# TensorE adds the shared row and four of eight weighted expert rows by f32 products with diagonal matrices; the roots are taken for two tiles at once

## The chip, the cores and the metric

The kernel runs on all eight cores of one Trainium2 chip. Each core takes one batch row of 2048 tokens with 1024 features, and the cores exchange nothing. The metric is the device time of the slowest core in microseconds.

## What is computed

One layer: an attention-like block (norm, four projections, a scan over the tokens, an output projection), then a mixture of 32 experts with the best 8 of them for each token, then a last layer norm and a residual. Only the end of it matters here:

```
gathered = jnp.take_along_axis(outs_t, topk_idx[:, :, None], axis=1)
final = (gathered * topk_w[:, :, None]).sum(1)
shared = _mlp(residuals, shared_gate, shared_up, shared_down)
return final.reshape(orig_shape) + shared
...
x = x + _layernorm(_L0_ffn_ref(_layernorm(x, axis=-1), ...), axis=-1)
```

For each token the output rows of its 8 experts are weighted and summed, the row of the shared expert is added, the sum is normalised over its 1024 features, and the layer's input `x` is added.

## The kernel before

The kernel is one program of blocks, one after another on every engine: `norm`, `proj`, a block for attention's end with routing and the shared expert, `experts` and `combine`. All engines meet between two blocks. There is no scheduler: each engine's order is written out by hand, and semaphores join the engines. The change is in `combine` alone (L1184 to L1261).

What comes in: `y_d` in HBM holds the output rows of the experts for 160 slots of 128 tokens in f32. `posu` says for each token and each of its 8 choices which row of `y_d` is its own, `w8` holds the 8 weights, `sh_d` in HBM the rows of the shared expert, and `arena` in SBUF the residual. `cz_a` is a correction for each token that goes into the bias. `identf` is the 128x128 unit matrix in f32, which the block before uses for transposes.

`combine` works through 16 tiles (`NTOK`) of 128 tokens by 1024 features. For tile i:

- GpSimd (POOL) issues 8 indirect gathers of 128 rows of 4 KB each into `gy[i % 2][k]` (L1208). There are two sets of buffers, so from tile 2 on it first waits for `f_acc`, the end of the sum of tile i-2.
- SyncE (SP) loads the shared rows into `shi[i % 2]` (L1216) and stores finished tiles (L1219, L1222).
- VectorE (DVE) adds the eight weighted rows to `shi` in place, one scalar_tensor_tensor for each (L1246). Each waits for the one before. Then come the statistics (L1252, L1254, L1255), the inverse root in `rsqrt` (L90 to L105: a bit trick and three Newton steps, each operation on 128x1 values), the scale and the bias in `fr` (L1258, L1259), and the residual of the tile before (`residual`, L1239).
- ScalarE (ACT) applies scale and bias and writes `ot[i % 2]` (L1232).
- TensorE (PE) has nothing to do in this block.

Of the kernel before, what the change touches and what calls it, by code (L numbers as in the profile page):

```python
# [15 lines left out]
DM = 1024  # L16
# [6 lines left out]
NTOK = 16  # L23
TOPK = 8
# [20 lines left out]
def build():  # L45
    nc = bass.Bass("TRN2", target_bir_lowering=False)
# [26 lines left out]
    out_v = out_d.rearrange("(p i) d -> p i d", i=NTOK)  # L73
# [3 lines left out]
    def sem(name):  # L77
        return nc.alloc_semaphore(name)

    def sb(stack, name, shape, dt):  # L80
        return stack.enter_context(nc.sbuf_tensor(name, shape, dt))


    s_dv = sem("s_dv")
    dv = Count()

    def own(v, ins):

        ins.then_inc(s_dv, 1)
        v.wait_ge(s_dv, dv.up())  # L90

    def rsqrt(v, out, var, scr, eps=LN_EPS):

        ve, y, u = scr[0], scr[1], scr[2]
        own(v, v.tensor_scalar(ve, var, eps, None, ALU.add))  # L95
        own(v, v.tensor_scalar(u.bitcast(U32), ve.bitcast(U32), 1, None, ALU.logical_shift_right))  # L96
        own(v, v.tensor_scalar(y.bitcast(U32), u.bitcast(U32), -1.0, float(0x5f3759df), ALU.mult, ALU.add))  # L97
        for c in (1.0, 4.0, 256.0):
            if var.shape[1] == 1:
                own(v, v.scalar_tensor_tensor(u, ve, y, y, ALU.mult, ALU.mult))  # L100
# [11 lines left out]
    identf = sb(es, "identf", [128, 128], F32)  # L112
# [10 lines left out]
    cz_a = sb(es, "cz_a", [128, NTOK], F32)  # L123
    w8 = sb(es, "w8", [128, NTOK, TOPK], F32)
# [8 lines left out]
    rs2 = [rs_sc[:, 4 * i:4 * i + 2] for i in range(3)]  # L133
    rs1 = [rs_sc[:, 4 * i:4 * i + 1] for i in range(3)]
# [40 lines left out]
    with ExitStack() as s0:  # L175
# [19 lines left out]
        with nc.Block("norm", no_gpsimd_drain=True) as block:  # L195
            @block.gpsimd
            def _(g):
                g.iota(io1[:, :], [[1, 128]], channel_multiplier=0, allow_small_or_imprecise_dtypes=True).then_inc(s_io, 1)
                g.iota(io2[:, :], [[0, 128]], channel_multiplier=1, allow_small_or_imprecise_dtypes=True).then_inc(s_io, 1)
                g.memset(zeros[:, :], 0).then_inc(s_zero, 1)  # L200
                load_wpj(g, 0)
                g.iota(io32[:, :], [[1, NE]], channel_multiplier=0, allow_small_or_imprecise_dtypes=True).then_inc(s_io, 1)
                g.iota(it160[:, :], [[1, SLOTS]], channel_multiplier=0, allow_small_or_imprecise_dtypes=True).then_inc(s_io, 1)
                g.iota(j128[:, :], [[128, 16]], channel_multiplier=0, allow_small_or_imprecise_dtypes=True).then_inc(s_io, 1)
                g.iota(pcol[:, :], [[0, 1]], channel_multiplier=1, allow_small_or_imprecise_dtypes=True).then_inc(s_io, 1)
                g.iota(tokid[:, :], [[1, NTOK]], channel_multiplier=NTOK).then_inc(s_io, 1)
                stage_expert(g, 0)
                load_wpj(g, 1)
                stage_expert(g, 1)
# [973 lines left out]

    f_g = [sem("f_g0"), sem("f_g1")]  # L1184
    f_sh = [sem("f_sh0"), sem("f_sh1")]
    f_acc = sem("f_acc")
    f_c = sem("f_c")
    f_o = sem("f_o")
    f_fin = sem("f_fin")
    f_st = [sem("f_st0"), sem("f_st1")]  # L1190

    with ExitStack() as s4:
        gy = [[sb(s4, f"gy{i}_{k}", [128, DM], F32) for k in range(TOPK)] for i in range(2)]
        shi = [sb(s4, f"shi{i}", [128, DM], F32) for i in range(2)]
        ot = [sb(s4, f"ot{i}", [128, DM], F32) for i in range(2)]
        fst = sb(s4, "fst", [128, 12], F32)
        fmv = sb(s4, "fmv", [128, 2], F32)
        fr = [sb(s4, f"fr{i}", [128, 2], F32) for i in range(2)]

        with nc.Block("combine", no_gpsimd_drain=True) as block:  # L1200
            @block.gpsimd
            def _(g):
                for i in range(NTOK):
                    if i >= 2:
                        g.wait_ge(f_acc, i - 1)
                    for k in range(TOPK):
                        n = i * TOPK + k
                        g.indirect_dma_start(gy[i % 2][k][:, :], None, y_d,  # L1208
                                             bass.IndirectOffsetOnAxis(ap=posu[:, n:n + 1], axis=0)).then_inc(f_g[i % 2], 16)

            @block.sync
            def _(y):
                for i in range(NTOK):
                    if i >= 2:
                        y.wait_ge(f_o, i - 1)
                    y.dma_start(shi[i % 2][:, :], sh_v[:, i, :]).then_inc(f_sh[i % 2], 16)  # L1216
                    if i >= 2:
                        y.wait_ge(f_fin, i - 1)
                        y.dma_start(out_v[:, i - 2, :], ot[i % 2][:, :]).then_inc(f_st[i % 2], 16)  # L1219
                for i in range(NTOK - 2, NTOK):  # L1220
                    y.wait_ge(f_fin, i + 1)
                    y.dma_start(out_v[:, i, :], ot[i % 2][:, :]).then_inc(f_st[i % 2], 16)  # L1222
                y.wait_ge(f_st[0], 16 * NTOK // 2)
                y.wait_ge(f_st[1], 16 * NTOK // 2)

            @block.scalar
            def _(s):
                for i in range(NTOK):
                    s.wait_ge(f_c, i + 1)
                    if i >= 2:  # L1230
                        s.wait_ge(f_st[i % 2], 16 * (i // 2))
                    s.activation(ot[i % 2][:, :], shi[i % 2][:, :], AF.Identity, bias=fr[i % 2][:, 1:2],  # L1232
                                 scale=fr[i % 2][:, 0:1]).then_inc(f_o, 1)

            @block.vector
            def _(v):
                def residual(i):
                    v.wait_ge(f_o, i + 1)
                    v.tensor_tensor(ot[i % 2][:, :], ot[i % 2][:, :], arena[:, i, :], ALU.add).then_inc(f_fin, 1)  # L1239

                for i in range(NTOK):
                    acc = shi[i % 2]
                    v.wait_ge(f_sh[i % 2], 16 * (i // 2 + 1))
                    v.wait_ge(f_g[i % 2], 16 * TOPK * (i // 2 + 1))
                    for k in range(TOPK):
                        step = v.scalar_tensor_tensor(acc[:, :], gy[i % 2][k][:, :], w8[:, i, k:k + 1], acc[:, :],  # L1246
                                                      ALU.mult, ALU.add)
                        if k < TOPK - 1:
                            own(v, step)
                    step.then_inc(f_acc, 1)  # L1250
                    v.wait_ge(f_acc, i + 1)
                    v.bn_stats(fst[:, 0:6], acc[:, 0:512]).then_inc(s_dv, 1)  # L1252
                    dv.up()
                    own(v, v.bn_stats(fst[:, 6:12], acc[:, 512:1024]))  # L1254
                    own(v, v.bn_aggr(fmv[:, :], fst[:, :]))  # L1255
                    f = fr[i % 2]
                    rsqrt(v, f[:, 0:1], fmv[:, 1:2], rs1)
                    own(v, v.tensor_scalar(f[:, 1:2], fmv[:, 0:1], f[:, 0:1], None, ALU.mult))  # L1258
                    v.tensor_tensor(f[:, 1:2], cz_a[:, i:i + 1], f[:, 1:2], ALU.subtract).then_inc(f_c, 1)  # L1259
                    if i:  # L1260
                        residual(i - 1)  # L1261
                residual(NTOK - 1)

    es.close()
# [43 lines left out]
```

## Time and profile before

| | |
|---|---|
| median of three runs | 2986.02 us (2861.27 to 3014.27) |
| the profiled execution: its own time | 2845.67 us |
| its span on the slowest core (core 7) | 2843.9 us |
| spans of the other cores | 2743.3 to 2816.2 us |
| busy share of the span: PE, DVE, ACT, POOL | 65%, 40%, 23%, 28% |
| `combine` on core 7, first gather to the end | 2545.9 to 2843.9 us, 298.0 us |

The times before and below are of one execution, on its slowest core; the median is of three others. Shares of busy time over the whole span are averages over blocks with different limits, so what `combine` is limited by is read from windows and rows of that block.

### The profile page before, as it was taken

Reading aid. Unit: us, or ns where it says so; the run is one execution under the profiler, and the core shown is the slowest. Engines: PE = TensorE matmul, PEld = TensorE weight load, DVE = VectorE, ACT = ScalarE, POOL = GpSimd, SP = SyncE. Lnnn points to the kernel's source line nnn. Section 1 sums busy time; section 2 is a strip of 40 time slices with the busy share of each in tenths; the row PEclk is TensorE's granted clock in tenths of the full one; section 3 lists DMA queues with packets and bytes.
Section 4 is the critical chain, followed back from the end, with each engine's and each line's share of the span. In section 5 each row is a group of like instructions: output and inputs, shape, how many; then the busy total and the mean of one; then the engine's idle time right before and its main releaser. Section 6 shows DMA issues by size and latency. Waiting matters only on the chain. (4 is left out here: it accounts for less than half of the span.)

```text
span 2843.9 us, 31325 instructions; the slowest of 8 cores (2743.3 to 2843.9 us)
## 1 busy us (share of the span) xinstructions
PE 1847.9 (65%) x9903; PEld 926.3 (33%) x9903; DVE 1126.8 (40%) x2052; ACT 658.7 (23%) x858; POOL 796.5 (28%) x864
## 2 busy tenths in 40 slices
PE   1399985885823324312995899999899999970000
PEld 0144432332412214100442445545454555530000
DVE  5356652453713206600221223222232333328888
ACT  4722221120100012000221233333233333320000
POOL 0000000002000000575003345544354554534542
PEclk9999997997956555655997999999999999985555
DMA  9599999999999990066316786876766867848996
GB/s 188 81 119 119 122 124 132 121 119 124 178 123 114 123 125 30 13 77 85 83 64 209 236 274 196 281 271 191 250 211 177 270 181 223 264 142 296 305 299 220
DMA packets 125683, 480.71 MB, mean 169 GB/s; under 512 B 52020, under 2 KB 52276, under 8 KB 109654
## 3 DMA queue, kind: packets, MB, share of 16 engines
q0 software_dynamic: 88896, 344.18, 62.5%
q1 hardware_dynamic: 36630, 134.54, 13.1%
q8 instruction: 86, 1.41, 0.2%
q14 instruction: 71, 0.58, 0.1%
HBM read 897.80 MB, written 205.67 MB: 388 GB/s over the span
## 5 line engine op out<-in xcount | busy, mean ns | idle before, releaser
L346 PE MATMUL pj<-xn_fm,wpj 128*128 128x512 bf16 x2048 | 460.7, 389 | 64.9 <-DMA wpj<-wpj 58.3
L1177 DVE TENSOR_TENSOR hb<-sg,pu 128x512 bf16<-128x512 f32 x160 | 110.0, 688 | 652.2 <-ACT sg L1152 652.2
L1092 PE MATMUL pg<-wgu_sb,xT 128*128 128x512 bf16 x1280 | 315.8, 391 | 51.7 <-DMA wgu_sb<-wgu_st,widx 41.2
L346 PEld LDWEIGHTS pj<-xn_fm,wpj 128*128 128x128 bf16 x2048 | 204.0, 100 | 321.3 <-issue 91.7
L1094 PE MATMUL pu<-wgu_sb,xT 128*128 128x512 bf16 x1280 | 307.4, 384 | 0.0
L1115 PE MATMUL pyd<-wdn_sb,hT 128*128 128x512 bf16 x1280 | 302.4, 379 | 1.4 <-DVE hT L1163 1.0
L535 POOL DMA_INDIRECT ids_d<-tokid,lnT x128 | 126.3, 987 | 529.4 <-DVE posu L943 487.3
L1043 POOL DMA_INDIRECT wgu_sb<-wgu_st,widx x160 | 159.4, 996 | 363.8 <-PE pu L1094 360.6
L1036 POOL DMA_INDIRECT xg<-ln_d,ids_sb x160 | 155.4, 972 | 229.7 <-issue 229.7
L1152 ACT ACTIVATE sg<-pg 128x512 f32<-128x512 f32 x160 | 95.6, 597 | 501.7 <-PE pu L1094 493.8
L1051 POOL DMA_INDIRECT wdn_sb<-wdn_st,widx x160 | 159.3, 996 | 116.1 <-PE pxt L1082 94.0
L1208 POOL DMA_INDIRECT gy<-y_d,posu x128 | 135.8, 1061 | 151.9 <-DVE shi L1246 92.4
L1094 PEld LDWEIGHTS pu<-wgu_sb,xT 128*128 128x128 bf16 x1280 | 127.0, 99 | 157.2 <-issue 10.8
L1092 PEld LDWEIGHTS pg<-wgu_sb,xT 128*128 128x128 bf16 x1280 | 120.0, 100 | 176.8 <-issue 66.9
L1246 DVE SCALAR_TENSOR_TENSOR shi<-gy,w,shi 128x1024 f32<-128x1024 f32 x128 | 164.3, 1284 | 33.3 <-issue 21.6
L1115 PEld LDWEIGHTS pyd<-wdn_sb,hT 128*128 128x128 bf16 x1280 | 125.0, 98 | 152.7 <-issue 2.4
L591 PE MATMUL py<-wout_sb,arena 128*128 128x512 bf16 x512 | 125.5, 409 | 68.7 <-DVE arena L777 59.2
L601 PE MATMUL plg<-gwT,lnT 128*128 128x32 f32 x256 | 52.3, 376 | 171.3 <-ACT lnT L725 171.3
L1137 ACT COPY xT<-pxt 128x1024 bf16<-128x1024 bf16 x160 | 162.7, 1017 | 1.7 <-issue 1.4
L149 POOL DMA_DIRECT2D wpj<-wpj x16 | 9.0, 560 | 510.5 <-PE pj L346 386.9
L402 DVE TENSOR_TENSOR t1s<-pj,sgi 128x512 f32<-128x512 f32 x64 | 44.3, 692 | 233.0 <-ACT sgi L384 220.7
L1143 ACT COPY yt<-pyd 128x512 f32<-128x512 f32 x160 | 93.8, 586 | 178.4 <-PE pyd L1115 168.3
(194 smaller groups left out, 2019.7 us busy)
## 6 DMA issues: line engine op xcount, KB each, us to landing
y_d<-yt SPq DMA_DIRECT2D x160, 512.0 KB
wgu_st<-wgu POOLq DMA_DIRECT2D x64, 1024.0 KB
wdn_st<-wdn POOLq DMA_DIRECT2D x32, 1024.0 KB
wpj<-wpj POOLq DMA_DIRECT2D x16, 1024.0 KB, 53.4
arena<-x SPq DMA_DIRECT2D x4, 2048.0 KB, 47.8
xt<-x SPq DMA_DIRECT2D x8, 1024.0 KB, 57.2
sh_d<-wout_sb SPq DMA_DIRECT2D x16, 512.0 KB, 3.9
shi<-sh_d SPq DMA_DIRECT2D x16, 512.0 KB
```

Source lines behind the costliest of these rows:

```text
L346: last = t.matmul(pj[bank][:, :], w[:, kc, :], xn_fm[:, kc, tt * 512:(tt + 1) * 512], start=(kc == 0), stop=(kc == DC - 1))
L535: g.indirect_dma_start(ids_d, bass.IndirectOffsetOnAxis(ap=scu[:, n:n + 1], axis=0), tokid[:, n // TOPK:n // TOPK + 1], None).then_inc(s_s ...
L591: last = t.matmul(py[k % 2][:, half * 512:(half + 1) * 512], arena_b[:, k, hc, :], wout_sb[:, hc, half * 512:(half + 1) * 512], start=(hc ...
L1036: g.indirect_dma_start(xg[i % XG][:, :], None, ln2_d, bass.IndirectOffsetOnAxis(ap=ids_sb[:, n:n + 1], axis=0)).then_inc(e_xg[i % XG], 16)
L1043: g.indirect_dma_start(wgu[i % LISTS][:, :], None, wgu_st, bass.IndirectOffsetOnAxis(ap=widx[:, n:n + 1], axis=0), bounds_check=last_row, ...
L1051: g.indirect_dma_start(wdn[i % LISTS][:, :], None, wdn_st, bass.IndirectOffsetOnAxis(ap=widx[:, n:n + 1], axis=0), bounds_check=last_row, ...
L1092: t.matmul(pg[i % 2][:, :], xT[i % 2][:, c, :], w[:, 0, c, :], start=(c == 0), stop=(c == DC - 1))
L1094: last = t.matmul(pu[i % 2][:, :], xT[i % 2][:, c, :], w[:, 1, c, :], start=(c == 0), stop=(c == DC - 1))
L1115: last = t.matmul(pyd[:, half * 512:(half + 1) * 512], hT[i % 2][:, c, :], w[:, c, half * 512:(half + 1) * 512], start=(c == 0), stop=(c = ...
L1137: s.copy(xT[i % 2][:, :, :], pxt[:, :].rearrange("p (c k) -> p c k", k=128)).then_inc(e_xte, 1)
L1208: g.indirect_dma_start(gy[i % 2][k][:, :], None, y_d, bass.IndirectOffsetOnAxis(ap=posu[:, n:n + 1], axis=0)).then_inc(f_g[i % 2], 16)
L1246: step = v.scalar_tensor_tensor(acc[:, :], gy[i % 2][k][:, :], w8[:, i, k:k + 1], acc[:, :], ALU.mult, ALU.add)
```

## The change

The sum of a tile is now shared between TensorE and VectorE. ScalarE writes four 128x128 matrices `dg` for each tile (`diagonals`), each with one of the first four weights of the 128 tokens on its diagonal. TensorE makes, for each half of 512 features, one product of `identf` with `shi` and four products of `dg[k]` with `gy[k]`, all in f32, summed in PSUM (`pc[i % 2]`): 10 products for a tile. VectorE starts from `pc` and adds the other four weighted rows into a buffer of their own, `acc[i % 4]`. The inverse root, scale and bias are computed for two tiles at once (`scales`), and so scaling, residual and store of a tile come later: two tiles behind the sum in place of one. GpSimd waits for the sum (`f_acc`) and for TensorE (`f_pe`) before it fills a set of `gy` again. SyncE's load of `shi` now waits for TensorE instead of ScalarE. `own` is as before: the next VectorE instruction waits for this one.

```
 gpsimd:
                     if i >= 2:
                         g.wait_ge(f_acc, i - 1)
+                        g.wait_ge(f_pe, i - 1)
 sync:
                     if i >= 2:
-                        y.wait_ge(f_o, i - 1)
+                        y.wait_ge(f_pe, i - 1)
                     y.dma_start(shi[i % 2][:, :], sh_v[:, i, :]).then_inc(f_sh[i % 2], 16)
-                    if i >= 2:
-                        y.wait_ge(f_fin, i - 1)
-                        y.dma_start(out_v[:, i - 2, :], ot[i % 2][:, :]).then_inc(f_st[i % 2], 16)
+                    if i >= 4:
+                        y.wait_ge(f_fin, i - 3)
+                        y.dma_start(out_v[:, i - 4, :], ot[i % 2][:, :]).then_inc(f_st[i % 2], 16)
+            @block.tensor
+            def _(t):
+                for i in range(NTOK):
+                    t.wait_ge(f_dg, i + 1)
+                    t.wait_ge(f_sh[i % 2], 16 * (i // 2 + 1))
+                    t.wait_ge(f_g[i % 2], 16 * TOPK * (i // 2 + 1))
+                    if i >= 2:
+                        t.wait_ge(f_acc, i - 1)
+                    for half in range(2):
+                        hs = slice(half * 512, half * 512 + 512)
+                        t.matmul(pc[i % 2][:, hs], identf[:, :], shi[i % 2][:, hs], start=True, stop=False)
+                        for k in range(PEK):
+                            last = t.matmul(pc[i % 2][:, hs], dg[i % 2][:, k, :], gy[i % 2][k][:, hs],
+                                            start=False, stop=(k == PEK - 1))
+                    last.then_inc(f_pe, 1)
 scalar:
+                def diagonals(i):
+                    if i >= 2:
+                        s.wait_ge(f_pe, i - 1)
+                    for k in range(PEK):
+                        step = s.activation(dg[i % 2][:, k, :], identf[:, :], AF.Copy, scale=w8[:, i, k:k + 1])
+                    step.then_inc(f_dg, 1)
 vector:
-                    v.wait_ge(f_sh[i % 2], 16 * (i // 2 + 1))
                     v.wait_ge(f_g[i % 2], 16 * TOPK * (i // 2 + 1))
-                    for k in range(TOPK):
-                        step = v.scalar_tensor_tensor(acc[:, :], gy[i % 2][k][:, :], w8[:, i, k:k + 1], acc[:, :],
+                    v.wait_ge(f_pe, i + 1)
+                    if i >= 4:
+                        v.wait_ge(f_o, i - 3)
+                    own(v, v.scalar_tensor_tensor(ac[:, :], gy[i % 2][PEK][:, :], w8[:, i, PEK:PEK + 1], pc[i % 2][:, :],
+                                                  ALU.mult, ALU.add))
+                    for k in range(PEK + 1, TOPK):
+                        step = v.scalar_tensor_tensor(ac[:, :], gy[i % 2][k][:, :], w8[:, i, k:k + 1], ac[:, :],
                                                       ALU.mult, ALU.add)
+                def scales(m):
+                    if m >= 2:
+                        v.wait_ge(f_o, 2 * (m - 1))
+                    rsqrt(v, fr[m % 2][:, :], fmv[:, :, 1], rs2)
+                    own(v, v.tensor_tensor(fc[m % 2][:, :], fmv[:, :, 0], fr[m % 2][:, :], ALU.mult))
+                    v.tensor_tensor(fc[m % 2][:, :], cz_a[:, 2 * m:2 * m + 2], fc[m % 2][:, :], ALU.subtract).then_inc(f_c, 1)
+                for i in range(NTOK):
+                    weighted(i)
+                    if i % 2:
+                        scales(i // 2)
+                    if i >= 2:
+                        residual(i - 2)
+                residual(NTOK - 2)
                 residual(NTOK - 1)
```

VectorE before, tile 1 in its place between tile 0's end and tile 2 (the eight sums, the first of them named with what it waits for, the statistics, the last step of the bias, and tile 0's residual):

```order
L1246 SCALAR_TENSOR_TENSOR shi1<-gy1_0,w8,shi1 128x1024 [waits f_sh1,f_g1]
L1246 SCALAR_TENSOR_TENSOR shi1<-gy1_1,w8,shi1 128x1024 [waits s_dv]
...
L1246 SCALAR_TENSOR_TENSOR shi1<-gy1_7,w8,shi1 128x1024 [waits s_dv]
L1252 BN_STATS fst<-shi1 128x6 [waits f_acc]
...
L1255 BN_AGGR fmv<-fst 128x2 [waits s_dv]
...
L1259 TENSOR_TENSOR fr1<-cz_a,fr1 128x1 [waits s_dv]
L1239 TENSOR_TENSOR ot0<-ot0,arena 128x1024 [waits f_o]
L1246 SCALAR_TENSOR_TENSOR shi0<-gy0_0,w8,shi0 128x1024 [waits f_sh0,f_g0]
```

VectorE now, tiles 2 and 3 and the start of tile 4:

```order
L1285 SCALAR_TENSOR_TENSOR acc2<-gy0_4,w8,pc0 128x1024 [waits f_g0,f_pe]
L1288 SCALAR_TENSOR_TENSOR acc2<-gy0_5,w8,acc2 128x1024 [waits s_dv]
...
L1288 SCALAR_TENSOR_TENSOR acc2<-gy0_7,w8,acc2 128x1024 [waits s_dv]
L1294 BN_STATS fst<-acc2 128x6 [waits f_acc]
...
L1297 BN_AGGR fmv<-fst 128x2 [waits s_dv]
L1308 TENSOR_TENSOR ot0<-ot0,arena 128x1024 [waits s_dv,f_o]
L1285 SCALAR_TENSOR_TENSOR acc3<-gy1_4,w8,pc1 128x1024 [waits f_g1,f_pe]
...
L1297 BN_AGGR fmv<-fst 128x2 [waits s_dv]
L95 TENSOR_SCALAR rs_sc<-fmv 128x2 [waits s_dv]
...
L1304 TENSOR_TENSOR fc1<-cz_a,fc1 128x2 [waits s_dv]
L1308 TENSOR_TENSOR ot1<-ot1,arena 128x1024 [waits f_o]
L1285 SCALAR_TENSOR_TENSOR acc0<-gy0_4,w8,pc0 128x1024 [waits f_g0,f_pe,f_o]
```

Each tile has four sums in place of eight, and the first of them waits for TensorE (`f_pe`). The root's steps stand behind every second tile only, and the residual is that of two tiles before.

TensorE, at the start of the block (before, it has no row there):

```order
L1244 MATMUL pc0<-shi0,identf 128x512 [waits f_dg,f_sh0,f_g0]
L1246 MATMUL pc0<-gy0_0,dg0 128x512
...
L1246 MATMUL pc0<-gy0_3,dg0 128x512
L1244 MATMUL pc0<-shi0,identf 128x512
...
L1246 MATMUL pc0<-gy0_3,dg0 128x512
L1244 MATMUL pc1<-shi1,identf 128x512 [waits f_dg,f_sh1,f_g1]
L1246 MATMUL pc1<-gy1_0,dg1 128x512
```

The first product of a tile waits for the matrices, the shared rows and all eight gathers; five products fill each half of `pc0`, and then tile 1 begins.

## Rows read from the trace of the kernel before

**Rows 1.** The page: spans of the cores, and the costliest groups of `combine`.

```profile
core 7: 2843.9 us, clock 0.828
...
L1208 POOL DMA_INDIRECT gy<-y_d,posu x128 | 135.8, 1061 | 151.9 <-DVE shi L1246 92.4
...
L1246 DVE SCALAR_TENSOR_TENSOR shi<-gy,w,shi 128x1024 f32<-128x1024 f32 x128 | 164.3, 1284 | 33.3 <-issue 21.6
```

**Rows 2.** Timeline: start us, us, engine, line, operation; VectorE from tile 1, last tile.

```profile
2579.82 11.01 DVE L1246 SCALAR_TENSOR_TENSOR shi<-gy,w,shi 128x1024 f32<-128x1024 f32 x8
...
2595.89 1.23 DVE L1239 TENSOR_TENSOR ot<-ot,arena 128x1024 f32<-128x1024 f32 x1
...
2822.04 11.00 DVE L1246 SCALAR_TENSOR_TENSOR shi<-gy,w,shi 128x1024 f32<-128x1024 f32 x8
...
2833.14 0.69 DVE L1252 BATCH_NORM_STATS2 fst<-shi 128x6 f32<-128x512 f32 x1
...
2839.64 1.23 DVE L1239 TENSOR_TENSOR ot<-ot,arena 128x1024 f32<-128x1024 f32 x1 [0.32 <-ACT ot L1232]
```

**Rows 3.** Windows of `combine`: length, busy of each engine, PEclk, DMA share, GB/s.

```profile
2579.82:2822.04 242.22, 0.00 (x0) 0.00 (x0) 209.71 (x336) 19.59 (x16) 117.20 (x110) 0.50 0.90 299
2586.00:2604.00 18.00, 0.00 (x0) 0.00 (x0) 15.67 (x26) 1.24 (x1) 9.64 (x10) 0.50 1.00 345
...
2810.00:2815.00 5.00, 0.00 (x0) 0.00 (x0) 4.58 (x5) 0.00 (x0) 0.00 (x0) 0.50 1.01 408
...
2817.00:2821.00 4.00, 0.00 (x0) 0.00 (x0) 2.61 (x15) 0.00 (x0) 0.00 (x0) 0.50 0.00 1
```

**Rows 4.** Timeline of POOL's gathers (tiles 0 and 15) and the first sum.

```profile
2545.93 0.96 POOL L1208 DMA_INDIRECT gy<-y_d,posu  x1 [23.88 <-PEq L1200]
...
2563.69 1.28 DVE L1246 SCALAR_TENSOR_TENSOR shi<-gy,w,shi 128x1024 f32<-128x1024 f32 x1 [21.57 <-issue]
...
2799.05 0.94 POOL L1208 DMA_INDIRECT gy<-y_d,posu  x1 [2.71 <-DVE shi L1246]
...
2808.60 1.12 POOL L1208 DMA_INDIRECT gy<-y_d,posu  x1 [0.27 <-issue]
```

**Rows 5.** Core 0, the gathers' line: time from issue to landing.

```profile
DMA to landing us min/median/max: 4.4/8.2/13.2
```

**Rows 6.** Timeline of TensorE: f32 products, transposes, bf16 products.

```profile
6.36 1.91 PE L290 MATMUL pk<-crow,onesc 1*128 1x512 f32 x2
32.74 1.01 PE L296 MATMUL pt<-identb,xn_tmp 128*128 128x128 bf16 x8 [24.47 <-ACT xn_tmp L271]
...
837.55 3.59 PE L601 MATMUL plg<-gwT,lnT 128*128 128x32 f32 x16 [53.13 <-ACT lnT L725]
...
842.70 8.23 PE L591 MATMUL py<-wout_sb,arena 128*128 128x512 bf16 x32
...
2525.98 0.61 PE L1082 MATMUL pxt<-identb,xg 128*128 128x128 bf16 x8
```

**Rows 7.** Windows of TensorE at work and idle, columns as in rows 3.

```profile
842.00:844.00 2.00, 2.00 (x9) 1.11 (x8) 0.00 (x0) 0.00 (x0) 0.00 (x0) 0.50 1.52 179
844.00:846.00 2.00, 2.00 (x8) 0.82 (x7) 0.00 (x0) 0.00 (x0) 0.00 (x0) 0.74 0.64 75
...
854.00:856.00 2.00, 0.00 (x0) 0.00 (x0) 1.17 (x8) 0.00 (x0) 0.00 (x0) 0.82 0.35 41
...
1105.00:1109.00 4.00, 4.00 (x19) 3.64 (x19) 1.05 (x6) 0.91 (x2) 0.00 (x0) 0.50 0.17 66
```

**Rows 8.** Groups of nearby operations on VectorE and ScalarE.

```profile
L384 ACT ACTIVATE sgi<-pj 128x512 f32<-128x512 f32 x64 | 38.2, 597 | 209.0 <-PE pj L346 147.2 <-DVE t1s L402 61.8
...
L777 DVE SCALAR_TENSOR_TENSOR arena<-xt,r_a,py 128x1024 f32<-128x1024 f32 x16 | 20.5, 1280 | 262.0 <-DMA xt<-x 218.3 <-PE py L591 42.2 <-DVE bmv L781 1.3
...
L102 DVE TENSOR_TENSOR rs_sc<-rs_sc 128x2 f32<-128x2 f32 x24 | 3.9, 162 | 2.5
...
L719 ACT ACTIVATE sco<-plg 128x32 f32<-128x32 f32 x16 | 3.0, 187 | 58.0 <-PE plg L601 58.0
```

More of the change, by code:

```diff
@@ L1185, in build @@
     f_sh = [sem("f_sh0"), sem("f_sh1")]
+    f_dg = sem("f_dg")
+    f_pe = sem("f_pe")
     f_acc = sem("f_acc")
@@ L1190, in build @@
     f_st = [sem("f_st0"), sem("f_st1")]
+    PEK = 4
     with ExitStack() as s4:
+        pc = [s4.enter_context(nc.psum_tensor(f"pc{i}", [128, DM], F32)) for i in range(2)]
         gy = [[sb(s4, f"gy{i}_{k}", [128, DM], F32) for k in range(TOPK)] for i in range(2)]
         shi = [sb(s4, f"shi{i}", [128, DM], F32) for i in range(2)]
+        dg = [sb(s4, f"dg{i}", [128, PEK, 128], F32) for i in range(2)]
+        acc = [sb(s4, f"acc{i}", [128, DM], F32) for i in range(4)]
         ot = [sb(s4, f"ot{i}", [128, DM], F32) for i in range(2)]
         fst = sb(s4, "fst", [128, 12], F32)
-        fmv = sb(s4, "fmv", [128, 2], F32)
+        fmv = sb(s4, "fmv", [128, 2, 2], F32)
         fr = [sb(s4, f"fr{i}", [128, 2], F32) for i in range(2)]
+        fc = [sb(s4, f"fc{i}", [128, 2], F32) for i in range(2)]
         with nc.Block("combine", no_gpsimd_drain=True) as block:
@@ L1214, in _ @@
                     if i >= 2:
-                        y.wait_ge(f_o, i - 1)
+                        y.wait_ge(f_pe, i - 1)
                     y.dma_start(shi[i % 2][:, :], sh_v[:, i, :]).then_inc(f_sh[i % 2], 16)
-                    if i >= 2:
-                        y.wait_ge(f_fin, i - 1)
-                        y.dma_start(out_v[:, i - 2, :], ot[i % 2][:, :]).then_inc(f_st[i % 2], 16)
-                for i in range(NTOK - 2, NTOK):
+                    if i >= 4:
+                        y.wait_ge(f_fin, i - 3)
+                        y.dma_start(out_v[:, i - 4, :], ot[i % 2][:, :]).then_inc(f_st[i % 2], 16)
+                for i in range(NTOK - 4, NTOK):
                     y.wait_ge(f_fin, i + 1)
@@ L1226, in _, with scaled @@
             @block.scalar
             def _(s):
-                for i in range(NTOK):
-                    s.wait_ge(f_c, i + 1)
+                def diagonals(i):
[4 more added lines that the diff above has]
+                    step.then_inc(f_dg, 1)
+                def scaled(i):
+                    m = i // 2
+                    s.wait_ge(f_c, m + 1)
@@ L1230, in _ @@
                     if i >= 2:
                         s.wait_ge(f_st[i % 2], 16 * (i // 2))
-                    s.activation(ot[i % 2][:, :], shi[i % 2][:, :], AF.Identity, bias=fr[i % 2][:, 1:2],
-                                 scale=fr[i % 2][:, 0:1]).then_inc(f_o, 1)
+                    s.activation(ot[i % 2][:, :], acc[i % 4][:, :], AF.Identity, bias=fc[m % 2][:, i % 2:i % 2 + 1],
+                                 scale=fr[m % 2][:, i % 2:i % 2 + 1]).then_inc(f_o, 1)
+                diagonals(0)
@@ L1235, in _ @@
+                for i in range(NTOK):
+                    if i + 1 < NTOK:
+                        diagonals(i + 1)
+                    if i >= 2:
+                        scaled(i - 2)
+                scaled(NTOK - 2)
+                scaled(NTOK - 1)
             @block.vector
             def _(v):
-                def residual(i):
-                    v.wait_ge(f_o, i + 1)
-                    v.tensor_tensor(ot[i % 2][:, :], ot[i % 2][:, :], arena[:, i, :], ALU.add).then_inc(f_fin, 1)
@@ L1241, in _, with weighted @@
-                for i in range(NTOK):
-                    acc = shi[i % 2]
-                    v.wait_ge(f_sh[i % 2], 16 * (i // 2 + 1))
-                    v.wait_ge(f_g[i % 2], 16 * TOPK * (i // 2 + 1))
-                    for k in range(TOPK):
-                        step = v.scalar_tensor_tensor(acc[:, :], gy[i % 2][k][:, :], w8[:, i, k:k + 1], acc[:, :],
+                def weighted(i):
+                    ac = acc[i % 4]
+                    v.wait_ge(f_g[i % 2], 16 * TOPK * (i // 2 + 1))
+                    v.wait_ge(f_pe, i + 1)
[5 more added lines that the diff above has]
+                        step = v.scalar_tensor_tensor(ac[:, :], gy[i % 2][k][:, :], w8[:, i, k:k + 1], ac[:, :],
@@ L1251, in _, with residual @@
                     v.wait_ge(f_acc, i + 1)
-                    v.bn_stats(fst[:, 0:6], acc[:, 0:512]).then_inc(s_dv, 1)
+                    v.bn_stats(fst[:, 0:6], ac[:, 0:512]).then_inc(s_dv, 1)
                     dv.up()
[L1254 to L1261, printed above, removed]
+                    own(v, v.bn_stats(fst[:, 6:12], ac[:, 512:1024]))
+                    own(v, v.bn_aggr(fmv[:, i % 2, :], fst[:, :]))
+                def scales(m):
[4 more added lines that the diff above has]
+                    v.tensor_tensor(fc[m % 2][:, :], cz_a[:, 2 * m:2 * m + 2], fc[m % 2][:, :], ALU.subtract).then_inc(f_c, 1)
+                def residual(i):
+                    v.wait_ge(f_o, i + 1)
+                    v.tensor_tensor(ot[i % 2][:, :], ot[i % 2][:, :], arena[:, i, :], ALU.add).then_inc(f_fin, 1)
+                for i in range(NTOK):
+                    weighted(i)
+                    if i % 2:
+                        scales(i // 2)
+                    if i >= 2:
+                        residual(i - 2)
+                residual(NTOK - 2)
                 residual(NTOK - 1)
```

## The prediction, made before the changed kernel ran

> **What bounds the kernel now.** The last stage alone is changed, so it is read first: on the slowest core it runs from the first gather at 2545.93 us to the end at 2843.9 us, 298 us of the span [rows 1, 4]. The chain of waits names L1246 of VectorE there, so the second view is VectorE's timeline. The reader is to see that it never rests: eight sums take 11.01 us (1.38 each), statistics, root and residual the rest, and from tile 1's first sum (2579.82) to tile 15's (2822.04) fourteen tiles pass in 242.2 us, 17.3 us a tile [rows 2]. The third view is the windows, to see who comes next. DMA is busy for 0.90 of that stretch at 299 GB/s, and moves 345 GB/s where its share is 1.00 [rows 3]. A tile moves eight gathers, a load and a store of 0.524 MB each, 5.24 MB. That is 17.5 us at 299 and 15.2 us at 345. So DMA stands right behind VectorE. POOL waits for VectorE's sum before it gathers again [rows 1]: there are two sets of buffers, and this loop is the third limit.
>
> **What VectorE gives up.** Four sums of 1.38 us go, 5.5 us a tile. The first of those left reads PSUM; L777, the same operation with a PSUM operand, takes 1280 ns, so that costs nothing extra [rows 8]. The root is taken once for two tiles: thirteen operations and two more, about 0.27 us each with the gap, some 4.1 us for two tiles; the narrow work took 2.9 us plus the last two steps for each. That saves about 1.2 us a tile. VectorE would need about 10.6 us a tile and is no longer the limit.
>
> **What TensorE takes on.** Ten f32 products of 128x512 a tile. The trace has one such product at L290, with one row of weights: two records of a mean 1052 ns together take 1.91 us, so they start 0.86 us apart, and a product costs 1.72 us [rows 6]. Which clock level was that? The granted clock reads 1.00 there, but eight transposes soon after take 1.01 us where eight late ones, at 1.00, take 0.61 us [rows 6]. I take it that the first rows ran at the lower level (1.2 GHz). Ten products then cost 17.2 us at the lower and 8.6 us at the higher level. The f32 weights are hidden: sixteen such loads with little else take 3.59 us at 0.50, 0.22 us each, under 0.86 [rows 6].
>
> The Trainium skill (FP8 and Floating Point Precision, TensorE Precision Notes) says that true FP32 takes four passes through the array. An estimate from it is 4 x 512 columns at 1.2 GHz, 1.71 us, so by that page the row was indeed at the lower level. Were it wrong, the product would be 3.44 us at the lower level, and that is the last rival below.
>
> **Which clock the products get.** All through the stage the clock stands at 0.50 [rows 3]. In the middle of the kernel TensorE took up work at 837.55, went over to dense bf16 products at 842.70, and the clock rose at about 845.0 (0.74 on average from 844 to 846): 2.3 us after the dense work began, 7.5 us after the first [rows 6, 7]. Work ended at 850.9 and the clock fell at about 855.3 (0.82 from 854 to 856), 4.4 us later. Between the bounds of 2.3 and 7.5 us I take 5 us at the lower level for each tile, since f32 products stream densely from their start. A tile's ten products then last 5 + 12.2 / 2 = 11.1 us (bounds 9.8 and 12.4). Against it stand f32 bursts of 5.3 us with gaps of 1.4 us, where six windows from 1097 to 1121 us all show 0.50; one stands in the rows [rows 7]. Half of that work was narrow products that wait for weights, half transposes.
>
> The Trainium skill (TensorE: Matmul & The Clock Gate, Part 4: PE-mode transpose) says that transposes don't count as busy for the clock. By that those windows say little against dense f32 products, and I keep 11.1 us. By the windows alone it would be 17.2 us, a rival below.
>
> **The new loop.** The sum of tile i frees its buffers; POOL issues the gathers of tile i+2; they land; TensorE does its ten products; VectorE its four sums. Two tiles are on their way at once, so two periods are one such round.
> - Gathers, from the first issue to the last landing: own bytes at 345 GB/s take 15.2 us, and about 1 us goes by until they flow: 16.2 us. The lower bound is the eighth issue after 9.55 us [rows 4] plus the shortest landing of 4.4 us [rows 5], 14.0 us. The upper bound is tile 15's: from 2799.05 to 2817, where DMA has gone silent, 17.9 us [rows 3, 4].
> - Products 11.1 us, sums 4 x 1.38 = 5.5 us.
> - Handing over: about 1 us in all; POOL's issue at 2799.05 follows a sum that ended 0.75 us before.
>
> Together 33.8 us, or 16.9 us a tile against 17.3. TensorE then rests 5.8 us in each tile, above the 4.4 us after which the clock fell, so each burst begins at the lower level again; the two figures fit. Fourteen tiles: 14 x (16.9 - 17.3) = -5.6 us.
>
> **Start and end.** Tile 0's rows are there after 17.8 us [rows 4]. Products until 28.9, then tile 1's at the high clock (its rows, 9.4 MB in all, are there at about 28.4) until 37.5, sums until 43.2 us. Before, tile 1's sum was done at 2579.82 + 11.01, 44.9 us after the first gather: -1.7 us. At the end, before, the last sum at 2833.04 was followed by 10.9 us. Now statistics (2.0), the root for two (4.1), residual of tile 13, two scalings on ScalarE and two residuals (4.1), and the last store (3.0, as 2843.9 less 2840.87 [rows 2]) make 13.2 us: +2.3 us.
>
> **What costs nothing.** ScalarE's four diagonals lie between 0.19 us (128x32) and 0.60 us (128x512) each [rows 8], 0.8 to 2.4 us a tile; they wait for TensorE's tile i-1 and are needed for i+1, a whole tile later, and ScalarE has 1.24 of 17 us to do. Were that cover gone, they would add up to 2.4 us a round. Scaling of tile i-2 stands behind them in ScalarE's queue, and VectorE asks for it after its next sum. Behind VectorE's new wait for TensorE stand the statistics and the residual of tile i-2, hence its store; `ot` is wanted two tiles later. SyncE's load of `shi` waits for TensorE's tile i-2, before the gathers of the same tile are even issued. POOL's second wait is met before its first.
>
> **The sum.** -5.6 - 1.7 + 2.3 = -5 us on the profiled execution: 2845.7 to about 2841 us, ratio 0.998. The median of the three runs shown stands 4.9% above that execution; at that level the forecast is 2986.0 x 0.998 = 2981 us.
>
> **Rivals.**
> - *DMA becomes the limit.* If the clock stays high through the gaps or the gathers land faster (14.0 us), the loop gives (14.0 + 9.8 + 6.5) / 2 = 15.2 us, and the bytes at 345 GB/s also 15.2. With 15.2 to 16 us a tile: -29 to -17 us. For it: 408 GB/s for a while in [rows 3]. Against it: that was with POOL silent. Chance 0.22. To be over 2% (57 us) faster, a tile would have to take 13.2 us, 397 GB/s throughout on all cores: 0.03.
> - *The clock never rises for f32 products.* 17.2 us a tile; the loop is (15 to 16.2 + 17.2 + 6.5) / 2 = 19.4 to 20.0 us, 29 to 37 us more; the first two tiles end 13 us later (17.8 + 34.4 + 5.6 = 57.8) and the end 2.3: +44 to +53 us, 1.5 to 1.9%, at the edge of 2%. For it: the six windows at 0.50. Chance 0.22.
> - *The product is dearer than I read it*, and the kernel slower by over 2%. If the row of L290 ran at the higher level, ten products cost 34.4 us at the lower and 17.2 at the higher; TensorE works nearly without rest and keeps the higher level, 17.2 to 19.7 us a tile. Loop 20 to 21.2 us, +38 to +55, start +15, end +2: +55 to +72 us. It decides from 17.7 us of TensorE a tile on. Against it: the pace of the transposes. Chance 0.05.
> - *My forecast*, 16.2 to 17.8 us a tile: -15 to +8 us. Chance 0.48.
>
> **How the numbers follow.** About 2% is what a measurement of this kernel can tell from no change. No case but the last rival, the edge of the second and the tail of the first leaves it: faster 0.03, within 0.88, slower 0.09 (0.05 and a fifth of 0.22). The mechanisms span -29 to +53 us. The runs shown of one and the same kernel span 2861 to 3014 us, and the profiled one 2846, so the range has to hold both levels: 2846 - 25 to about 3014 + 25, 2821 to 3040 us.
>
> **What would show it.** In the changed profile: bursts of 20 matmul records a tile, of about 11 us, clock 0.50 at their start and 1.00 at their end; VectorE waiting for TensorE before each first sum; gathers with 16 to 17 us from issue to the last landing; 16.9 us from tile to tile. A clock of 0.50 throughout is the second rival; DMA at 1.00 and TensorE waiting for gathers only is the first. A stage before the last that differs, or gathers slowed by TensorE's reads, would make me wrong in a way not priced here.

## The result and the profile after

Over 18 runs each, the changed kernel took 2893.7 us in the median and the kernel before 2866.2 us; the ratio is 1.0082 (95% interval 1.0046 to 1.0118), so the change costs 0.8%, some 23 us. The forecast was 5 us less. Its level of 2981 us rested on a median of three runs, 4% above that of eighteen. The median measured does lie inside the forecast's range of 2821 to 3040 us, but that says little for the working: the range is 219 us wide, and the mechanisms it priced span 82 us. (The ratios in this document leave out executions in which a die was disturbed, and the medians hold all of them, so the two need not agree.)

The span of the profiled execution's slowest core, core 7 again, grew by 30.4 us. Of these 7.9 us are not the change's: the first gather came at 2553.8 instead of 2545.9 us. The stage itself took 320.5 us, 22.5 more than the 298.0 of before. In the median of the eight cores it went from 298.9 to 325.6 us.

The costliest groups of the page that belong to the stage (the columns as in [rows 1]), and the waits of the stage (engine and line, releaser, us in total, times, longest):

```profile
L1216 POOL DMA_INDIRECT gy<-y_d,posu x128 | 133.3, 1042 | 172.1 <-DVE acc L1288 111.2
...
L1244 PE MATMUL pc<-shi,identf 128*128 128x512 f32 x64 | 42.9, 758 | 139.3 <-DMA gy<-y_d,posu 118.7
```

```profile
DVE acc L1285 <- PE pc L1246: 148.9, 16, 30.5
PE pc L1244 <- DMA gy<-y_d,posu: 118.7, 15, 16.9
POOL gy L1216 <- DVE acc L1288: 111.2, 10, 17.3
...
ACT ot L1264 <- DMA out<-ot: 9.3, 2, 6.7
```

The reader sees a ring: VectorE waits for TensorE (149 us), TensorE for gathers (119 us), the gathers for VectorE's sum (111 us). No engine is the limit; the way round is. The windows say the same. First the fourteen tiles from the start of tile 1's sum to that of tile 15's (sums about 18.5 us apart), then one pair of tiles in pieces (columns as in [rows 3]):

```profile
2593.60:2853.10 259.50, 143.36 (x281) 59.52 (x280) 126.29 (x216) 33.33 (x66) 113.49 (x107) 0.78 0.79 272
2621.10:2641.20 20.10, 6.89 (x16) 2.69 (x15) 12.47 (x27) 2.52 (x5) 14.06 (x14) 0.75 0.87 296
2620.00:2622.00 2.00, 2.00 (x5) 0.94 (x4) 1.79 (x4) 0.00 (x0) 0.88 (x1) 0.71 0.00 0
2622.00:2624.00 2.00, 2.00 (x6) 0.81 (x6) 1.24 (x2) 0.00 (x0) 1.73 (x2) 1.00 0.41 88
2624.00:2634.00 10.00, 3.99 (x10) 1.49 (x8) 5.49 (x5) 1.28 (x4) 5.96 (x7) 0.87 0.92 281
2634.00:2648.00 14.00, 6.80 (x12) 3.07 (x13) 4.95 (x19) 1.24 (x1) 7.63 (x8) 0.60 1.03 413
2654.70:2661.00 6.30, 6.30 (x11) 2.68 (x12) 5.36 (x7) 0.00 (x0) 1.99 (x2) 0.73 0.30 72
```

DMA's share fell from 0.90 to 0.79 and its rate from 299 to 272 GB/s [rows 3]. It moves no slower when it works (272 / 0.79 is 344, 299 / 0.90 is 332); it works less. The timeline of TensorE and of the gathers for tiles 2 to 6 shows where it rests:

```profile
2604.34 2.04 PE L1244 MATMUL pc<-shi,identf 128*128 128x512 f32 x2 [10.72 <-DMA gy<-y_d,posu]
2606.17 4.27 PE L1246 MATMUL pc<-gy,dg 128*128 128x512 f32 x8
2610.28 1.02 PE L1244 MATMUL pc<-shi,identf 128*128 128x512 f32 x2
2611.14 3.60 PE L1246 MATMUL pc<-gy,dg 128*128 128x512 f32 x8
2617.47 1.77 PE L1244 MATMUL pc<-shi,identf 128*128 128x512 f32 x2 [2.74 <-DMA gy<-y_d,posu]
...
2624.39 3.60 PE L1246 MATMUL pc<-gy,dg 128*128 128x512 f32 x8
2641.20 2.04 PE L1244 MATMUL pc<-shi,identf 128*128 128x512 f32 x2 [13.21 <-DMA gy<-y_d,posu]
...
2648.34 3.60 PE L1246 MATMUL pc<-gy,dg 128*128 128x512 f32 x8
2654.62 1.38 PE L1244 MATMUL pc<-shi,identf 128*128 128x512 f32 x2 [2.69 <-DMA gy<-y_d,posu]
```

```profile
2621.12 0.94 POOL L1216 DMA_INDIRECT gy<-y_d,posu  x1 [11.70 <-DVE acc L1288]
...
2630.56 1.02 POOL L1216 DMA_INDIRECT gy<-y_d,posu  x1 [0.27 <-issue]
2634.36 0.94 POOL L1216 DMA_INDIRECT gy<-y_d,posu  x1 [2.77 <-DVE acc L1288]
...
2642.94 0.94 POOL L1216 DMA_INDIRECT gy<-y_d,posu  x1 [0.27 <-issue]
2658.74 0.94 POOL L1216 DMA_INDIRECT gy<-y_d,posu  x1 [14.86 <-DVE acc L1288]
```

The gathers of tile 4 are issued from 2621.12 and their products begin at 2641.20, 20.1 us later; those of tile 5 from 2634.36 and 2654.62, 20.3 us. Two tiles run close together (their products begin 13.4 us apart, then 25.7), and between the last landing of a pair (2654.6) and the next bytes (about 2661) DMA is nearly idle. The same gap stands before each of the seven pairs on this core, with a share near 0 for some 4 us.

### The profile page after: what moved, and what is told of

The parts are those of the page before. It is cut to its first block and busy times, and to the rows that moved or that the text cites. A ratio compares the mean times of both kernels' runs of the same rounds, so it can differ in the third digit from the quotient of the medians.

```text
span 2874.3 us, 31873 instructions; the slowest of 8 cores (2789.9 to 2874.3 us)
## 1 busy us (share of the span) xinstructions
PE 2009.9 (70%) x10223; PEld 993.8 (35%) x10223; DVE 1031.7 (36%) x1916; ACT 678.3 (24%) x922; POOL 794.0 (28%) x864
## 5 line engine op out<-in xcount | busy, mean ns | idle before, releaser
L1244 PE MATMUL pc<-shi,identf 128*128 128x512 f32 x64 | 42.9, 758 | 139.3 <-DMA gy<-y_d,posu 118.7
```

## The experiments

Each run is read by the same four numbers, taken from its trace on every core: the period (from the first statistics of tile 1 to those of tile 15, divided by 14), the mean time from a tile's first gather issued to its first product ("gathers" below), the time from tile 15's first statistics to the end of the span ("end"), and the whole stage from its first gather. Where eight cores differ, the least and the greatest are given, or the median where it says so.

| kernel | period, us | gathers, us | end, us | stage, median us | ratio to before (95%) |
|---|---|---|---|---|---|
| before | 17.3 to 17.4 | - | 10.8 to 11.6 | 298.9 | 1 |
| changed | 18.5 to 19.9 | 20.0 to 22.3 | 15.6 to 16.5 | 325.6 | 1.0082 (1.0046 to 1.0118) |
| e1_spaced | 18.0 to 19.6 | 19.2 to 22.1 | 15.6 to 16.0 | 330.2 | 1.0102 (1.0012 to 1.0191) |
| e2_split | 15.5 to 16.4 | - | 15.6 to 15.8 | 279.6 | none; 2818.4 beside 2861.0 us |
| e3_beside | 17.3 to 17.4 | - | 10.8 to 51.1 | 298.3 | none |
| e4_two | 15.6 to 16.4 | - | 15.6 to 16.1 | 280.6 | none; 2836.1 beside 2861.0 us |
| e5_start | 15.7 to 16.7 | - | 15.6 to 15.8 | 283.1 | 0.9909 (0.9834 to 0.9984) |
| e6_free | 16.3 to 17.0 | - | 15.6 to 16.0 | 292.7 | 0.9949 (0.9879 to 1.0018) |
| e7_no_stores | 17.6 to 18.0 | 17.4 to 18.2 | 15.6 to 15.7 | 308.4 | 1.0045 (0.9941 to 1.0149) |
| e8_roots | 16.2 to 16.8 | - | 15.6 to 15.7 | 289.2 | none |
| e9_single | 15.6 to 16.2 | - | 11.1 to 12.4 | 275.8 | none; 2814.4 beside 2836.7 us |
| e10_split_again | 15.5 to 16.3 | - | 15.6 to 15.8 | 282.2 | 1.0014 (0.9895 to 1.0132) |

"None" means that the runs gave no ratio; in three rows the medians of all executions, this kernel's beside the kernel before's, stand there instead. They are weaker than a ratio. All five executions of e2_split (2806.3 to 2835.4 us) lie below the shortest of thirteen of the kernel before (2839.8). "Gathers" has a plain meaning only where all eight rows are waited for and all are refilled together.

**e1_spaced: are the tiles' positions to blame?**

```
+                    if i == 1:
+                        g.wait_ge(f_g[0], 16 * TOPK)
```

> The changed kernel, with one wait more: GpSimd issues tile 1's gathers only when tile 0's have landed. Theory A (bunching): in the changed kernel two tiles run close behind each other (sums 13.2 us apart, then 24 us), their gathers share the DMA engines, and DMA is silent for 4 to 6 us once per pair; the distance of the first two tiles is handed on from pair to pair. Spaced apart at the start, the period falls from 18.5 to about 17.2 us a tile and the stage gets about 14 us shorter in all (18 from the periods, 4 to 5 given back at the start). Theory B (TensorE's f32 reads or products slow the transfers themselves): the period stays at 18.5 us and the time is that of the changed kernel plus about 4 us. Theory C (the loop's sum alone counts, however the tiles lie: gathers 20 us, products 10.7, sums 5.5, handing over 1): also 18.5 us, with gathers of 20 us even though no two tiles overlap.

The period stayed at 18.0 to 19.6 us. On core 0 the sums of tiles 1, 2 and 3 ended 17.4, 16.9 and 16.6 us after the one before, with gathers of 17.1 and 15.9 us for tiles 2 and 3. That is my forecast's loop, in life, for as long as no store was under way. From tile 4 on the gathers took 20.2, 16.9 and 20.7 us, and the ends lay 21.3, 12.6 and 25.1 us apart: the pairs were back. So the distance is not handed on, as theory A said it was, and the stage (330.2 us in the median) is no shorter. Theory C missed in part too: it wanted gathers of 20 us even without overlap. Even spacing does not last, and what it would give over sixteen tiles stays open. Why tiles fall into pairs I did not settle.

**e3_beside: do f32 products slow the transfers?** The kernel before, with products that nobody waits for:

```
+            @block.tensor
+            def _(t):
+                for i in range(NTOK):
+                    for half in range(2):
+                        hs = slice(half * 512, half * 512 + 512)
+                        for k in range(10):
+                            t.matmul(pc[i % 2][:, hs], identf[:, :], arena[:, (i + k) % NTOK, hs],
+                                     start=(k == 0), stop=(k == 9))
```

> The kernel before, with TensorE streaming 320 f32 products of 128x512 from the residual in SBUF (identity times a tile) through the whole last stage, into PSUM that nobody reads. Theory B (f32 products slow the transfers): GB/s over DMA share falls clearly below the 332 of before (299 at 0.90), the landing of gathers gets longer, and the period rises above 17.3 us. Theories A and C: rate, landing and period stay as before, 17.3 us, and the ratio to the kernel before is 1.00 within 0.3%.

No. The same stretch of the stage (tile 1's statistics to tile 15's) on core 4 of this run, then on core 4 of the kernel before:

```profile
2507.30:2750.60 243.30, 231.71 (x540) 102.22 (x538) 210.28 (x336) 17.37 (x14) 109.38 (x104) 0.98 0.88 288
```

```profile
2554.40:2797.20 242.80, 0.00 (x0) 0.00 (x0) 210.29 (x337) 17.37 (x14) 109.23 (x104) 0.50 0.88 285
```

A window inside this stretch, core 4 of e3_beside, reads:

```profile
2600.00:2640.00 40.00, 40.00 (x94) 17.67 (x93) 35.24 (x53) 3.15 (x3) 20.77 (x20) 1.00 0.96 308
```

Rate, share and period are the same with TensorE busy nearly all the time as with TensorE idle. The period is 17.3 to 17.4 us on all eight cores in both kernels, and core 2, on the other die, moves 287 beside 286 GB/s. Theory B falls, as far as these products show it: they read the residual in SBUF and not the buffers that the gathers write. The same row settles my second rival: under f32 products alone the granted clock averages 0.98 and stands at 1.00 in the window inside. The total of this run says nothing, because on cores 6 and 7 the clock reads 0.81 and the 320 products outlast the stage (an end of 48 to 51 us).

**e4_two: what if TensorE has little to do?** Only the shared row is copied by TensorE, and four weighted rows are missing from the sum.

```
-                        t.matmul(pc[i % 2][:, hs], identf[:, :], shi[i % 2][:, hs], start=True, stop=False)
-                        for k in range(PEK):
-                            last = t.matmul(pc[i % 2][:, hs], dg[i % 2][:, k, :], gy[i % 2][k][:, hs],
-                                            start=False, stop=(k == PEK - 1))
+                        last = t.matmul(pc[i % 2][:, hs], identf[:, :], shi[i % 2][:, hs], start=True, stop=True)
```

> The changed kernel without the products of the diagonals: TensorE only copies the shared row (2 products a tile in place of 10), so four weighted rows are missing from the sum. Everything else stays. Products take 3.4 us a tile at the low clock in place of 10.7. Theory C (the sum of the loop): the round loses 7 us, 3.6 us a tile, down to the 15.2 to 16 us that the bytes need: a stage 35 to 45 us shorter than the changed kernel's. Theory A: the same or a little less, because a pair of tiles still moves together and DMA stays silent for a moment: 15.5 to 16.5 us. Theory B: the gain is larger than the loop gives and the rate at a DMA share of 1 rises above 345 GB/s.

The stage was 45 us shorter than the changed kernel's, the period 15.6 to 16.4 us. On core 7 DMA had a share of 0.92 and 311 GB/s. The products took 3.7 us a tile in place of 10.2 on core 7, 6.5 us of a round, and the round (two periods) lost 5.5. So the products' time counts nearly in full, down to about 16 us a tile, where DMA is the limit. This fits theory C (15.2 to 16 us), but theory A expected 15.5 to 16.5 us, so this run does not tell the two apart; e1_spaced and the next runs do.

**e2_split, e5_start and e6_free: the waits, split by rows.** TensorE reads `gy[0]` to `gy[3]`, VectorE `gy[4]` to `gy[7]`, but the change makes both wait for all eight and returns all eight together. e2_split makes both of these edits; e5_start the first and third hunk (with `f_h` counted for the last four gathers); e6_free the second alone.

```
 tensor:
-                    t.wait_ge(f_g[i % 2], 16 * TOPK * (i // 2 + 1))
+                    t.wait_ge(f_g[i % 2], 16 * PEK * (i // 2 + 1))
 gpsimd:
                     if i >= 2:
-                        g.wait_ge(f_acc, i - 1)
                         g.wait_ge(f_pe, i - 1)
                     for k in range(TOPK):
+                        if i >= 2 and k == PEK:
+                            g.wait_ge(f_acc, i - 1)
 vector:
-                    v.wait_ge(f_g[i % 2], 16 * TOPK * (i // 2 + 1))
+                    v.wait_ge(f_h[i % 2], 16 * (TOPK - PEK) * (i // 2 + 1))
```

> The changed kernel with the waits split by rows: TensorE waits for its own four gathers only, VectorE for the other four, and GpSimd refills TensorE's four buffers as soon as TensorE is done with them and the other four after VectorE's sum. Theories A and C (the buffers are held too long): products run while the last four gathers land and the first four are issued 5.5 us earlier, so the round loses 5 to 10 us and DMA becomes the limit: 15.5 to 16.5 us a tile, a stage some 30 to 45 us shorter than the changed kernel's, 0.3 to 0.8% below the kernel before. Theory B (transfers slowed by TensorE): the rate in the windows with a DMA share of 1 stays low and the period does not get under 17.5 us.

> The changed kernel with one half of the split: TensorE starts when its own four gathers have landed, VectorE waits for the other four; the buffers are all given back together after VectorE's sum, as in the changed kernel. With both halves of the split the period fell from about 19 to 16.0 us. Theory C (the loop's sum; a set of gathers takes 20 us and TensorE's 10.7 us come after it): the products now lie under the landing of the last four gathers, about 8 us of them hidden, so the round loses 6 to 8 us and the period falls to about 16 us by this half alone; the products then nearly end when the last gathers land. Theory A' (it is the early return of the buffers that keeps DMA fed): the period falls by 1 us or less, to about 18 us.

> The changed kernel with the other half of the split: TensorE and VectorE wait for all eight gathers as in the changed kernel, but GpSimd refills TensorE's four buffers when TensorE is done, 5.6 us before VectorE's sum ends, and the other four after the sum. Theory C: the round loses up to 5.6 us, 2 to 2.8 us a tile, period about 16.5 to 17 us, a stage 28 to 35 us shorter than the changed kernel's. Theory A' : this half gives nearly all of the gain, 16.0 us.

The windows of the fourteen tiles on core 7, first e2_split, then e5_start:

```profile
2526.30:2743.60 217.30, 147.30 (x280) 61.03 (x280) 125.62 (x216) 32.38 (x62) 113.63 (x101) 0.83 0.94 319
```

```profile
2569.90:2792.40 222.50, 147.83 (x280) 61.42 (x280) 126.53 (x217) 32.48 (x62) 107.32 (x106) 0.82 0.92 315
```

DMA's share is back at 0.94 and 0.92, above the kernel before. The early start alone took the median stage from 325.6 to 283.1 us: products now begin 14 to 16 us after a tile's first issue in place of 20 to 22, while its last gathers are still landing; the early return alone to 292.7 us; both to 279.6 us. The periods in the median of the cores, 16.4 us for the early start and 16.6 for the early return, lie close to what theory C said (16, and 16.5 to 17 us); theory A' had put 18 and 16.0. The two gains, 42 and 33 us, don't add up to more than 46: at about 16 us a tile DMA has a share of 0.94.

**e7_no_stores: what lengthens the gathers?** The rows of the first twelve tiles are not written to the output, and the waits for these stores are gone.

```
                     if i >= 4:
                         y.wait_ge(f_fin, i - 3)
-                        y.dma_start(out_v[:, i - 4, :], ot[i % 2][:, :]).then_inc(f_st[i % 2], 16)
```

> The changed kernel without the stores of the first twelve tiles (their rows of the output are not written). In the traces a set of gathers takes 17.5 us while no store is under way (tiles 2 and 3) and 20 us and more from tile 4 on, when the stores begin. Theory D (the stores are what lengthens the gathers): gathers stay at 17 to 17.5 us for all tiles and the period falls from about 19 to 17.2 us. Theory E (stores only cost their bytes, 0.52 MB of 5.24, and the rest of the 20 us comes from the two tiles' gathers running into each other and from the silence before them): gathers 18.5 to 19.5 us, period 18 to 18.5 us.

Gathers took 17.4 to 18.2 us, the period 17.6 to 18.0 us. Between the two theories, nearer to D: without stores the gathers are 2.6 us shorter in the median of the cores (17.8 for 20.4) and 2.3 us on core 7 (18.0 for 20.3), where the store's own 0.52 MB at 345 GB/s are worth 1.5 us. Even so they take 18 us, not 16.2. A round (two periods of 18.5, now 18.0 us, on core 7) lost only half of these 2.3 us, because the time from a sum's end to the next gather issued grew from 1.1 to 2.3 us: every second sum ended while GpSimd was still issuing the other set's eight gathers.

**e8_roots: the other part of the change by itself.** TensorE, `pc`, `dg` and the waits on them go; `PEK` is 0 and VectorE starts from `shi`, whose load waits for the sum (`f_acc`).

```
-                    v.wait_ge(f_pe, i + 1)
+                    v.wait_ge(f_sh[i % 2], 16 * (i // 2 + 1))
...
-                    own(v, v.scalar_tensor_tensor(ac[:, :], gy[i % 2][PEK][:, :], w8[:, i, PEK:PEK + 1], pc[i % 2][:, :],
+                    own(v, v.scalar_tensor_tensor(ac[:, :], gy[i % 2][PEK][:, :], w8[:, i, PEK:PEK + 1], shi[i % 2][:, :],
```

> The change without TensorE: all eight sums on VectorE as before, but with the root for two tiles at once, a buffer of their own for the sums, and scaling and store two tiles later. VectorE's work goes from 17.3 to about 16.1 us a tile by the root alone. If VectorE is the only limit: period 16.1 us, the end 5 us later, 12 us shorter than the kernel before (ratio 0.996). If DMA already stands at 16.0 us a tile, as in the run with the split waits: 16.2 to 16.8 us, 3 to 10 us shorter. If the loop (gathers 20, sums 11.1, handing over 1) were the limit it would be 16.1 us as well, so a period of 17 us or more would speak against my reading of both.

The period was 16.2 to 16.8 us and the median stage 289.2 us, 9.7 shorter than before's. That is the case in which DMA stands at about 16 us a tile (16.2 to 16.8 us, 3 to 10 us shorter). So one part of the change gains about 10 us, and TensorE's share in the sum, as it stands, costs 36 on top of that (325.6 against 289.2). The total time of this run, 2829 to 2950 us, gives no comparison.

**e9_single and e10_split_again: the best version.** e9_single takes the split waits and the root for one tile at a time again, with scaling, residual and store one tile behind the sum:

```
-                    if i % 2:
-                        scales(i // 2)
-                    if i >= 2:
-                        residual(i - 2)
-                residual(NTOK - 2)
+                    scale(i)
+                    if i:
+                        residual(i - 1)
```

> The split waits, and the root taken tile by tile again (scaling, residual and store one tile behind the sum in place of two). With the split waits DMA sets the period (16.0 us at a share of 0.93), VectorE works 10.6 us of it, so the 1.2 us a tile that the common root saves should be worth nothing, while the end should get shorter: after the last statistics begin, the stage with the root for two tiles runs on for 15.6 us, the kernel before for 10.8. Expected: period 16.0 to 16.2 us, 11 us after the last statistics begin, a stage 3 to 5 us shorter than with the split waits alone, 0.1 to 0.2% of the time. If the common root still mattered, the period would be 17 us or more.

> The kernel with the split waits once more, beside the last one on the same chip: 16.0 us a tile, a stage of 274 to 282 us, and a ratio to the kernel before of 0.985 to 0.992, since the stage is 20 us shorter than before's of 298 to 303.

The period is the same with either root (15.6 to 16.2 and 15.5 to 16.3 us), so the common root is worth nothing once DMA is the limit, and the end is 4.5 us shorter with single roots. The stage is 275.8 us in the median, 23 less than before's. The time: 2814.4 us beside 2836.7 for the kernel before, in the medians of all executions; no ratio came out. For the split waits the second set of runs gave 1.0014 with an interval of 2.4%, which tells nothing and misses the 0.985 to 0.992 expected, while their median of all executions, 2817.5 us, lies 0.7% under 2836.7. What is shown is the shorter stage, on every core, and the 0.9% of e5_start with its interval; the total gain of e9_single is not measured to better than about 1%.

## Why the prediction was wrong, step by step

The working put three terms against the profiled execution's stage. On core 7, forecast and trace:

| term | forecast | measured |
|---|---|---|
| first gather to the end of tile 1's sum | 43.2 us (-1.7) | 45.4 us (+0.5) |
| fourteen periods | 16.9 us each (-5.6) | 18.5 us each (+17.2) |
| after the last sum | 13.2 us (+2.3) | 15.7 us (+4.9) |
| together | -5 us | +22.5 us |

- **What failed: the gathers' 16.2 us in "The new loop".** The means over tiles 2 to 15 on core 7 are gathers 20.3, products 10.4, sums 5.5, handing over 1.1: 37.3 us a round and 18.6 a tile. The other terms were put at 11.1, 5.5 and 1 us, so the gathers' error of 4.1 us is more than all of the round's 3.5 us. The upper bound of 17.9 us was too low too, which is why the case "16.2 to 17.8 us a tile" did not hold the outcome and no rival did either: the true 18.5 lies between it and the cold clock's 19.4. The rows held a better figure. On core 7 the eighth gather is issued 9.6 us after the first, as forecast for the lower bound (9.55), but 10.7 us more pass until the products begin, where the bound took the shortest landing, 4.4 us. With the median landing of the same row, 8.2 us [rows 5], the sum is 17.8 us; without stores it was 9.8 + 8.2 = 18.0 us (e7_no_stores, core 7).
- What stands in its place, as far as the runs show: in the first tile of a pair about 2 us from the issue until bytes flow, where I had 1 (windows 2620 to 2624 above: 0 and 88 GB/s); and the stores, worth 2.3 us on core 7 (e7_no_stores), of which the 15.2 us for the bytes held 1.5. That is 1.8 of the 4.1 us. The rest, over 2 us, I put down to the other tile of the pair, whose gathers run at the same time (5.95 MB move in the 20.1 us of tile 4's gathers, at the mean rate of their window above, against the 5.24 MB of one tile); no run shows this by itself. I took the rate from a moment at which both buffer sets were being filled, when the queue never runs dry [rows 3]. In the new loop it runs dry in every pair, because both sets are held by TensorE and VectorE for 16 us. That is also why tile 15's 17.9 us was no upper bound: it came from a kernel in which DMA's share was 0.90 in the mean.
- **The first tiles and the end.** The start was 2.2 us too short. At the end I left out one wait: tile 15's scaling waits for a store to land before it may write `ot`, 2.6 us between the last two residuals:

```profile
2864.67 1.23 DVE L1308 TENSOR_TENSOR ot<-ot,arena 128x1024 f32<-128x1024 f32 x1
...
2866.22 1.23 DVE L1308 TENSOR_TENSOR ot<-ot,arena 128x1024 f32<-128x1024 f32 x1 [0.32 <-ACT ot L1264]
2868.70 1.24 ACT L1264 ACTIVATE ot<-acc,fc,fr 128x1024 f32<-128x1024 f32 x1 [2.58 <-DMA out<-ot]
2870.04 1.22 DVE L1308 TENSOR_TENSOR ot<-ot,arena 128x1024 f32<-128x1024 f32 x1 [2.59 <-ACT ot L1264]
```

- **TensorE's price was right.** Two records take 1.02 us at the high clock and 2.04 at the low one (L1244 above), eight take 3.60 us at the high clock, 0.43 us apart; half of what L290 showed [rows 6]. Bursts of 9.0 to 12 us were forecast as 11.1. Even tiles start at 0.50 and end at 1.00, as forecast. Odd tiles were not forecast to differ, but do: on core 7 those whose products begin 0.8 to 1.8 us after the last ones ended (7, 11, 13, 15) stay at the high clock and take 9.0 us, and those that begin 2.5 to 2.7 us after (3, 5, 9) fall to the low level for a while and take 10.7 us. The last rival falls, and so does the clock that never rises: f32 products alone kept it at 1.00 in e3_beside. The Trainium skill (TensorE: Matmul & The Clock Gate, Part 4: PE-mode transpose), by which transposes don't count as busy, was the reason to set the windows of [rows 7] aside; e3_beside agrees with the outcome, but no run here separates transposes from narrow products.
- **VectorE's side was right.** The sum from PSUM takes 1280 ns and the root for two is hidden. VectorE is busy for 126 of the 259.5 us. The forecast of 10.6 us a tile can't be seen as a period here, since VectorE waits.
- **ScalarE's side was right.** A diagonal costs 389 ns, 1.6 us a tile, and nobody waits for it:

```profile
L1256 ACT ACTIVATE dg<-identf,w 128x128 f32<-128x128 f32 x64 | 20.3, 389 | 166.6 <-PE pc L1246 166.6
...
L1264 ACT ACTIVATE ot<-acc,fc,fr 128x1024 f32<-128x1024 f32 x16 | 19.8, 1235 | 109.4 <-DVE fc L1304 59.0 <-issue 41.1 <-DMA out<-ot 9.3
```

- **The rival "DMA becomes the limit"** was the right price for another kernel: with the waits split it is 15.5 to 16.4 us a tile, where the rival said 15.2 to 16.

## What to carry to other kernels

When work moves from a full engine to an idle one in series, write down who holds the buffers and for how long: here eight sums of 11.0 us became products and sums of 16 us, and the transfers waited for both. Price a transfer that has to start from an empty queue by a stretch where the queue was empty, and add what else is on the engines then. Two readers of one buffer set want their own semaphores, for the start and for the return; the start alone took this kernel from 0.8% slower to 0.9% faster.

## What the runs showed of the hardware that was not expected

- DMA's rate at a full share is not one number. On core 7 of the changed kernel it was 281 GB/s at 0.92 from 2624 to 2634 us and 413 GB/s at 1.03 from 2634 to 2648 us, in the same loop. Whether the neighbour core's traffic, the store and load in the first stretch or the shallow queue makes the difference was not tried.
- A store of 0.52 MB beside a set of gathers went with gathers 2.3 us longer (20.3 against 18.0 us on core 7), more than the 1.5 us of its bytes at 345 GB/s.
- TensorE streaming f32 from SBUF nearly without a pause cost the DMA engines nothing (288 GB/s at 0.88, against 285 at 0.88).
